# A decoder layer's attention loop in pairs of steps, with the context turned by a DMA

**Trace summary.** One profiled execution on the slowest core, in us unless ns is written; L12 is line 12 of the kernel. 1 busy time (PEld: TensorE's weight loads), 2 busy tenths in 40 slices (PEclk: granted clock), 3 DMA queues, 4 the chain that ended last, 5 costly groups with the idle time before them and its releaser, 6 DMA issues.

```text
span 909.0 us, 22741 instructions
## 1 busy us (share of the span) xinstructions
PE 718.3 (79%) x8175; PEld 409.9 (45%) x8175; DVE 646.5 (71%) x1427; ACT 539.9 (59%) x904; POOL 544.5 (60%) x707
## 2 busy tenths in 40 slices
PE   6675558889988888898889888988885885878850
PEld 3563323334434444444444444444443445768750
DVE  5659876687787787877877878777777513667675
ACT  3230302488787787787777877877863593565530
POOL 5777831264667767768676557466645373535574
PEclk9755666699999999999999999999996697999985
DMA  5000055316332463443655532524423012434552
GB/s 149 34 0 2 0 122 85 81 34 106 89 72 82 71 125 92 83 108 61 132 93 172 83 69 48 115 54 65 82 71 49 8 38 88 135 127 127 156 156 55
DMA packets 59808, 75.42 MB, mean 83 GB/s; under 512 B 7906, under 2 KB 44098, under 8 KB 59714
## 3 DMA queue, kind: packets, MB, share of 16 engines
q1 hardware_dynamic: 56642, 70.82, 34.2%
q0 software_dynamic: 3072, 3.30, 1.4%
HBM read 43.24 MB, written 20.35 MB: 70 GB/s over the span
## 4 chain that ended last, share of the span: by engine, by line
PE 48%; DVE 20%; issue 11%; POOL 10%; DVEq 4%; POOLq 2%; SPq 2%; DMA 2%; ACT 1%; ACTq 0%
PE PS L1718 14%; PE PS L1685 12%; DVE mxs L1386 11%; PE PS L1510 4%; PE PS L1701 4%; POOL rows_dram L802 3%; POOL G L808 3%; PE PS L1512 3%; PE PS L1511 3%; PE PS L1548 2%; PE PS L1607 1%; DVEq L1389 1%; PE PS L1678 1%; DVE X L1160 1%; PE PS L1590 1%
## 5 line engine op out<-in xcount | busy, mean ns | idle before, releaser
L1386 DVE TENSOR_REDUCE mxs<-PS 128x1 f32<-128x481 f32 (+1 forms) x624 | 381.9, 650 | 128.8 <-PE PS L1685 118.3
L996 ACT ACTIVATE pr<-PS 128x800 f32<-128x800 f32 (+1 forms) x384 | 310.1, 837 | 113.6 <-PE PS L1701 111.5
L1685 PE MATMUL PS<-khi,qbd 64*128 64x481 f16 (+1 forms) x576 | 192.7, 388 | 75.9 <-DVE mxs L1386 72.3
L1718 PE MATMUL PS<-pr,vs 128*18 128x200 f32 x3072 | 170.8, 341 | 0.3 <-ACT pr L996 0.3
L1701 PE MATMUL PS<-qs,ks 57*128 57x200 f16 x1536 | 166.0, 253 | 2.1 <-ACT pr L996 2.0
L1685 PEld LDWEIGHTS PS<-khi,qbd 64*128 64x128 f16 x576 | 52.2, 94 | 178.0 <-DVE mxs L1386 138.0
L727 POOL TENSOR_TENSOR klo<-exact,khi 128x361 f16<-128x361 f32 x64 | 55.8, 873 | 91.5 <-ACT exact L925 91.5
L718 POOL TENSOR_TENSOR xlo<-exact,xhi 128x512 f16<-128x512 f32 (+1 forms) x48 | 52.6, 1098 | 92.1 <-ACT exact L917 92.1
L1718 PEld LDWEIGHTS PS<-pr,vs 128*18 128x18 f32 x3072 | 71.8, 98 | 58.1 <-issue 27.6
L1701 PEld LDWEIGHTS PS<-qs,ks 57*128 57x128 f16 x1536 | 68.1, 96 | 51.6 <-issue 31.2
L1510 PE MATMUL PS<-xT,wcur 128*128 128x128 f16 x320 | 59.0, 226 | 10.9 <-issue 9.9
(11 more groups left out here) (238 smaller groups left out, 1474.8 us busy)
## 6 DMA issues: line engine op xcount, KB each, us to landing
ks<-k_dram SPq DMA_DIRECT2D x192, 90.2 KB
ct<-in_ctx SPq DMA_DIRECT2D x16, 704.0 KB
wcur<-W_all SPq DMA_DIRECT2D x40, 256.0 KB, 2.6
k_dram<-khi SPq DMA_DIRECT2D x16, 361.0 KB, 3.0
k_dram<-klo SPq DMA_DIRECT2D x16, 361.0 KB, 3.5
xt<-rows_dram SPq DMA_DIRECT2D x40, 64.0 KB, 2.0
eo_dram<-eo SPq DMA_DIRECT2D x40, 64.0 KB, 2.1
wst<-in_L_ffn_Wg SPq DMA_DIRECT2D x8, 256.0 KB, 2.8
```

Source lines behind the costliest of these rows:

```text
L996: nc.scalar.activation(pr[u % 4][0:w, :, :, :].rearrange("p g h q -> p g (h q)"), score[h][0:w], ACT.Exp, scale=SCALE).then_inc(exp_done, 1)
L1386: nc.vector.reduce_max(mxs[s][:, tile, c:c + 1], mxp[unit_slot(s, unit)][:, 0:CHW[c]], AXL.X)\
L1685: nc.tensor.matmul(dst, rows, khi[s][half, keys], start=True, stop=True).then_inc(mx_filled, 1)
L1718: last = nc.tensor.matmul(pvp[32 * c:32 * c + 2 * VW, 2 * N * h:2 * N * (h + 1)], vs[s][:, place:place + 2, :].rearrange("p g i -> p (g i) ...
```

**Old kernel.**

- time, median of 3 runs: 915.43 us (914.5 to 917.44)
- the profiled execution, its own time: 910.95 us
- its span in the trace: 909.0 us
- TensorE busy: 718.3 us (79%)
- VectorE busy: 646.5 us (71%)
- ScalarE busy: 539.9 us (59%)
- GpSimd busy: 544.5 us (60%)
- phases with all four stages: about 181 to 692 us of the span
- expert work and end: about 760 to 909 us

**Computes.**

```python
def _layernorm(x, g, b, eps=1e-05):
    mu = jnp.mean(x, axis=-1, keepdims=True)
    var = jnp.var(x, axis=-1, keepdims=True)
    return (x - mu) * jax.lax.rsqrt(var + eps) * g + b
...
    qn = _layernorm(q, qln_g, qln_b)                    # q: 16 x 100 x 128
    q_ = qn @ Wq.T
    kk = _layernorm(k, kvln_g, kvln_b) @ Wk.T           # k = v = ctx: 16 x 1444 x 128
    vv = _layernorm(v, kvln_g, kvln_b) @ Wv.T
...
    scores = jnp.einsum('bqhd,bkhd->bhqk', qh, kh) / np.sqrt(DHEAD)
    attn = jax.nn.softmax(scores, axis=-1)
    y = jnp.einsum('bhqk,bkhd->bqhd', attn, vh).reshape(b, lq, d)
    g = jax.nn.sigmoid(qn @ Wg.T + bg)
    return y * g @ Wo.T
...
    logits = flat_x @ Wr                                # 8 experts, the best 2 of each token
    top_vals, top_idx = jax.lax.top_k(logits, TOP_K)
...
...
    x = _layernorm(x + attn(x)); x = _layernorm(x + xattn(x, ctx)); x = _layernorm(x + ffn(x))
```

**Change tried.** The loop has 12 pairs of steps in place of 24 steps. In a pair TensorE does both halves' scores, a maximum unit, the values of the pair before, a maximum unit, a fill, and the remaining maximum units; the tables LATE and SOON say how many units of which batch a pair has. The three T fills (float32 transposes of the normalised context on TensorE, copied out twice by ScalarE, low part made by GpSimd) are gone: GpSimd splits the normalised context into its two float16 parts before it is turned, and SyncE issues one transposing DMA for both parts of a batch. The routing of phase 14 is spread over six pairs, its comparisons are held in float16, the norm of the tokens ahead of it moves into the pairs of phase 13, and all scatters follow the placing of the maxima.

```diff
-MX_EARLY = 16
-EXP_AT = 9
+PAIRS = STEPS // 2
+LATE = (2, 2, 3, 4, 3, 3, 4, 2, 0, 0, 0, 0)
+SOON = (0, 0, 0, 0, 0, 0, 0, 0, 4, 4, 4, 4)
 CLEAR_AT = 9
-ROWS_AT = (2, 3, 5)
-MX_FROM = 15
-GATE_AT = ((-2, 17), (-2, 21), (-1, 2), (-1, 6))
-MX_UNTIL = 15
-STATS_FROM = 5
+ROWS_AT = (1, 2, 3)
+EXP_AT = 6
+NORM_FROM = 2
+GATE_AT = ((-2, 8), (-2, 9), (-2, 10), (-2, 11))
+CONTEXT_AT = 8
 TWO_ONES = struct.unpack("<f", struct.pack("<I", 0x3C003C00))[0]
-CONTEXT_AT = 8
-
-
-
-
-FILLS = {1: "T0", 3: "T1", 5: "T2", 6: "Y0", 7: "K0", 9: "K1", 11: "K2", 12: "K3",
-         15: "G0", 18: "O0", 19: "V0", 22: "V1", 23: "V2"}
-
-
-ROUTING = {1: "X0", 2: "X1", 4: "X2", 7: "L0", 11: "P0"}
-STAGE_OF = {"T": "A", "K": "A", "V": "B", "Y": "D", "G": "D", "O": "D", "X": "R", "L": "R", "P": "R"}
+
+
+
+
+FILLS = {1: "Y0", 2: "K0", 3: "K1", 4: "K2", 5: "K3", 6: "G0", 7: "O0", 8: "V0", 9: "V1", 10: "V2"}
+
+
+ROUTING = {0: "X0", 1: "X1", 2: "X2", 3: "L0", 7: "P0"}
+STAGE_OF = {"K": "A", "V": "B", "Y": "D", "G": "D", "O": "D", "X": "R", "L": "R", "P": "R"}
 AHEAD = {"A": 2, "B": 1, "C": 0, "D": -1, "R": 0}
 
 
...
-def mx_units(u, has, units):
-
-    def late(v):
-        return MX_EARLY + min(v, MX_UNTIL) * (units - MX_EARLY) // MX_UNTIL
-
-    def first(v):
-        return max(0, v - MX_FROM) * MX_EARLY // (STEPS - MX_FROM)
-
-    found = [(1, k) for k in range(late(u), late(u + 1)) if "B" in has]
-    return found + [(2, k) for k in range(first(u), first(u + 1)) if "A" in has]
-
-
-X_FILLS = ("T0", "T1", "T2")
+def mx_units(j, has):
+
+    soon, late = sum(SOON[:j]), sum(SOON) + sum(LATE[:j])
+    found = [(1, k) for k in range(late, late + LATE[j]) if "B" in has]
+    return found + [(2, k) for k in range(soon, soon + SOON[j]) if "A" in has]
+
+
 K_FILLS = ("K0", "K1", "K2", "K3")
 
 
...
-        xn = sb("xn", [P, KT, P], stack=early)
+        xr = sb("xr", [P, 2, KT, P], F16, early)
         exact = sb("exact", [P, S], stack=early)
-        xhi, xlo, khi, klo = ([sb(n + "0", [P, S], F16, early)] for n in ("xhi", "xlo", "khi", "klo"))
+        xh = [sb("xh0", [P, 2, KT * P], F16, early)]
+        khi, klo = ([sb(n + "0", [P, S], F16, early)] for n in ("khi", "klo"))
...
+            def turn_context(batch):
+
+                n, s = num(batch), batch[1]
+                sp.wait_ge(ctx_normed, n + 1)
+                if not isinstance(n, int) or n > 1:
+                    sp.wait_ge(w_filled, w_at("V2", n - 2) + 1)
+                sp.dma_start_transpose(xh[s][:, :, :].rearrange("p a (t k) -> p (a t) k", k=P),
+                                       xr[:, :, :, :].rearrange("p a t c -> p (a t c)")).then_inc(turned[s], 16)
+
             sp.wait_ge(ct_zeroed, 1)
             load_context((0, 0))
             for dst, src in loads:
                 sp.dma_start(dst, src).then_inc(weights_in, 16)
             load_context((0, 1))
+            turn_context((0, 0))
             load_context((1, 0))
+            turn_context((0, 1))
...
             def phase(batch, has):
+                if "A" in has and (not isinstance(batch[0], int) or num(batch) >= 0):
+                    turn_context(later(batch, 2))
...
                 if not isinstance(n, int) or n > 0:
-                    pool.wait_ge(w_filled, w_at("T2", n - 1) + 1)
-                nc.gpsimd.tensor_tensor(xn[:, :, :], ct[s][:, :, :], widen(csm[:, 1, :], P, P), ALU.mult)\
-                  .then_inc(ctx_normed, 1)
+                    pool.wait_ge(turned[1 - s], 16 * (batch[0] + s))
+                nc.gpsimd.tensor_tensor(ct[s][:, :, :], ct[s][:, :, :], widen(csm[:, 1, :], P, P), ALU.mult)
+                pool.drain()
+                nc.gpsimd.tensor_copy(xr[:, 0, :, :], ct[s][:, :, :])
+                pool.drain()
+                nc.gpsimd.tensor_tensor(xr[:, 1, :, :], ct[s][:, :, :], xr[:, 0, :, :], ALU.subtract).then_inc(ctx_normed, 1)
...
-            def low_context(batch):
-
-                n, s = num(batch), batch[1]
-                for k in range(TF):
-                    pool.wait_ge(w_read, w_at(f"T{k}", n) + 1)
-                    cols = slice(4 * P * k, min(4 * P * k + 4 * P, S))
-                    nc.gpsimd.tensor_tensor(xlo[s][:, cols], exact[:, cols], xhi[s][:, cols], ALU.subtract)\
-                      .then_inc(xlo_done, 1)
-
...
-                if "A" in has and not prepared("T0", num(later(batch, 2))):
-                    low_context(later(batch, 2))
...
-                    pool.wait_ge(rows_lo, EARLY)
-                    pool.wait_ge(rows_zeroed, 32)
-                    pool.wait_ge(placed, 1)
-                    scatter(0, 0, 0)
-                    scatter(0, 0, 1)
...
                 if here == B - 2:
-                    for b in range(1, SPLIT // 2):
+                    pool.wait_ge(rows_lo, EARLY)
+                    pool.wait_ge(rows_zeroed, 32)
+                    pool.wait_ge(placed, 1)
+                    for b in range(SPLIT // 2):
                         for c in range(2):
...
-                if kind == "T":
-                    w = min(4 * P, S - 4 * P * k)
-                    cols = slice(4 * P * k, 4 * P * k + w)
+                if kind == "K":
                     if k == 0:
                         wait_past(act, klo_done, KC * n)
-                    nc.scalar.activation(xhi[s][:, cols], wk[:, 0:w], ACT.Copy)
-                    nc.scalar.activation(exact[:, cols], wk[:, 0:w], ACT.Copy).then_inc(w_read, 1)
...
 
+            def exponent_step(batch, u):
+
+                n, h, w = num(batch), u % 2, P if u // 2 < KT - 1 else LAST
+                act.wait_ge(scored, STEPS * n + u + 1)
+                wait_past(act, pv_done, KT * n + u // 2 - 1)
+                nc.scalar.activation(pr[u % 4][0:w, :, :, :].rearrange("p g h q -> p g (h q)"), score[h][0:w],
+                                     ACT.Exp, scale=SCALE).then_inc(exp_done, 1)
+
             def phase(batch, has):
-                for u in range(STEPS):
+                for j in range(PAIRS):
                     if "C" in has:
-                        n, h, w = num(batch), u % 2, P if u // 2 < KT - 1 else LAST
-                        act.wait_ge(scored, STEPS * n + u + 1)
-                        wait_past(act, pv_done, KT * n + u // 2 - 1)
-                        nc.scalar.activation(pr[u % 4][0:w, :, :, :].rearrange("p g h q -> p g (h q)"), score[h][0:w],
-                                             ACT.Exp, scale=SCALE).then_inc(exp_done, 1)
-                    name = fill_at(u, has)
-                    if name and name[0] in "TKVGX":
-                        other = later(batch, AHEAD[STAGE_OF[name[0]]])
-                        if not prepared(name, num(other)):
-                            read_work(name, other)
-                    if "R" in has and u in ROWS_AT:
-                        high_rows(ROWS_AT.index(u))
-                    if "R" in has and u == EXP_AT:
+                        exponent_step(batch, 2 * j)
+                        exponent_step(batch, 2 * j + 1)
+                    for name in (routing_at(j, has), fill_at(j, has)):
+                        if name and name[0] in "KVGX":
+                            other = later(batch, AHEAD[STAGE_OF[name[0]]])
+                            if not prepared(name, num(other)):
+                                read_work(name, other)
+                    if "R" in has and j in ROWS_AT:
+                        high_rows(ROWS_AT.index(j))
+                    if "R" in has and j == EXP_AT:
                         exponentials(0)
 
             def high_rows(k):
...
-                larger, tied = RK[0][:, 0:n, :, :], RK[1][:, 0:n, :, :]
                 nc.vector.reduce_max(rsm[:, 0, blk], LG[:, blk, :], AXL.X)
-                nc.vector.tensor_tensor(larger, other, own, ALU.is_gt)
-                nc.vector.tensor_tensor(tied, other, own, ALU.is_equal)
+                nc.vector.tensor_tensor(RK[0][:, 0:n, :, :], other, own, ALU.is_gt)
                 dve.drain()
                 nc.vector.tensor_tensor(ex[:, blk, :], LG[:, blk, :], widen(rsm[:, 0, blk], N, E), ALU.subtract)\
                   .then_inc(logits_less_max, 1)
 
+            def tied_experts(g):
+
+                blk, n = BLOCKS[g], SIZES[g]
+                shape = [N, n, E, E]
+                other, own = LG[:, blk, :].unsqueeze(2).to_broadcast(shape), LG[:, blk, :].unsqueeze(3).to_broadcast(shape)
+                tied = RK[1][:, 0:n, :, :]
+                nc.vector.tensor_tensor(tied, other, own, ALU.is_equal)
+                dve.drain()
+                nc.vector.tensor_tensor(tied, tied, before[:, :, :].unsqueeze(1).to_broadcast(shape), ALU.mult)
+                dve.drain()
+
             def count_experts(g):
 
                 blk, n = BLOCKS[g], SIZES[g]
-                larger, tied = RK[0][:, 0:n, :, :], RK[1][:, 0:n, :, :]
-                nc.vector.tensor_tensor(tied, tied, before[:, :, :].unsqueeze(1).to_broadcast([N, n, E, E]), ALU.mult)
-                dve.drain()
```

(234 more changed lines are left out.)

12 lines of the change are left out of this document (2 added, 10 removed).

**Forecast.** GpSimd's chain was taken to bound a batch at 17.5 + 13.15 + 5 = 35.7 us. Gains of 5 us (12 batches), 6 us (last three) and 5 us (routing) sum to 16 us: 899 us, range 872 to 925.

**Outcome.** The kernel now needs 0.6% less time.

The changed kernel takes 909.04 us (median of 14 runs, 903.69 to 916.54); the kernel before, run beside it, 914.66 us (910.59 to 918.10). The ratio is 0.994, with a 95% interval of 0.9918 to 0.9962: faster by 5.6 us, or 0.6%, where 16 us were forecast. The profiled executions lie close together (908.37 and 910.95 us, spans 906.6 and 909.0), so the traces show where time moved; 2.4 us of span is all the difference that they have to explain, and the 5.6 us of the medians are not split any further here.

A forecast was written before the change was run, and what follows sets the result against it.

The forecast's parts named there:

- GpSimd's chain takes over and hides what the pairs give: Steady batch: GpSimd's chain, lengthened by cast and subtraction, sets 35.7 us although the new loop alone would take 33.5 us.
- the new loop alone at 33.5 us a batch: Steady batch without GpSimd's limit: turning off TensorE saves 2.0 us, pairing removes some waits; 33.5 us instead of 36.1.
- From the end of the keys to the placed queries: GpSimd's chain after the keys' last low part: 13.15 us as before, plus 5 us for cast and subtraction.
- A batch at 35.7 us, 5 us gained over 12 batches: Steady loop: 17.5 + 13.15 + 5 = 35.7 us a batch, 0.4 us less each, 5 us over 12 batches.
- the term for the keys: Steady batch: the keys' last piece ends about 17.5 us after the scores' start, where it was 21.0 us.
- The last three batches gain 6 us and the routing in pieces 5 us: Loop's end: three batches without normalisation gain some 2 us each; routing in pieces removes 5 of 13.0 us waiting on maxima.
- The prologue (all ahead of the loop) even: Ahead of the loop: low parts go out and splits come in, taken as no gain or loss.
- The ways to slower: Keys keeping their 21.0 us, about 940 us, or a slow transposing transfer, unpriced; chance of a slower kernel 0.27.
- the keys would keep their old 21.0 us: Strongest way to slower: GpSimd's chain is then 39 us and 12 batches cost 35 us more, about 940 us.
- A late transposing transfer: Other way to slower: a slow transposing DMA would act like keys that keep their 21.0 us; no size given.

**Why the prediction was wrong in its size.**

The main cause of the outcome: the change lengthens GpSimd's chain by the split of the context, 1.46 us for the cast and 3.10 us for the subtraction of each batch, and that chain holds the next batch's first scores. The new loop is faster, but in ten of twelve batches TensorE waits 1.6 to 2.4 us (mostly 1.7) for the placed queries and then runs for some us at a granted clock of 0.50, the level of 1.2 GHz. So a batch takes 36.2 us on the average of eleven after 36.1 us before. With the subtraction left out in the loop the kernel took 868.5 us and an undisturbed batch 32.6 us; with the subtraction done twice it took 950.1 us.

The forecast was a gain of 16 us; in the traces the gain is 2.4 us. Two terms of the sum failed, by about as much. The twelve steady batches were to gain 5 us and lost 3.9; the last three batches with the routing were to gain 11 us and gained 3.7.

- *GpSimd's chain takes over and hides what the pairs give: right.* The forecast had the new loop alone at 33.5 us a batch; undisturbed it takes 32.6 us where GpSimd doesn't hold it, and 33.6 us on the average. From the end of the keys to the placed queries it had 18.15 us; the trace has 479.19 to 497.03, or 17.84 us, and 17.9 us on the average.
- *A batch at 35.7 us, 5 us gained over 12 batches: wrong, and the step that failed is the term for the keys.* The forecast let the keys end 17.5 us after the scores' start, an estimate that names no low clock behind the wait. They end 18.1 us after it on the average of the twelve batches (16.5 to 19.3), which is 7 us over the twelve. In the one batch that kept its full clock they ended after 16.5 us. Behind a wait the clock is at 0.50: values take 1.54 us instead of 0.87, scores 0.85 instead of 0.52. With matmuls that nobody reads put into the wait the clock stayed at 1.00, the keys ended after 16.5 us in nearly every batch, a batch took 34.5 us and the kernel 888.5 us, 20.5 us less. Without the low clock the forecast of 899 us would thus have been too high, not too low; the 17.5 us came near because two errors, 1 us too much at full clock and 1.6 us too little for the low clock, partly cancel. That is luck.
- *A stop that no step of the forecast has.* In one of the twelve batches TensorE stood still for 2.60 us in the middle of its scores, and the next scores came 3.4 us after their queries were ready. That is 3.4 us of the profiled execution; its cause stays open.
- *The last three batches gain 6 us and the routing in pieces 5 us: wrong, 3.7 us of the 11 came.* Cut at the copy of the weighted values that closes each batch, the first of the last four phases still normalises a context, belongs to the steady batches and loses 2.6 us (35.8 to 38.4). The next gains 1.7 us (38.2 to 36.5), about the 2 us forecast. The routing's phase gains 5.3 us (49.6 to 44.3) where 7 us were forecast, 5 for the routing and 2 as a batch: the waits of TensorE's weight loads for maxima in that region fall from 13.0 to 7.8 us. The last phase was to gain 2 us and loses 3.3 (19.5 to 22.8); this is the step that failed here, and the forecast had no row for what the scatters do to it. All scatters (GpSimd's writes of the token rows for the experts) now stand behind the placing of the maxima on GpSimd; TensorE waits 2.66 us there for the gated values, which GpSimd makes between scatters, and before the change it didn't wait for them. That these scatters are the cause of the whole 3.3 us was read from the traces and not tried.
- *The prologue (all ahead of the loop) even: nearly.* Up to the first batch's close the change gains 2.4 us.
- *The ways to slower.* That the keys would keep their old 21.0 us did not come: 18.1 us. A late transposing transfer was not met in this kernel, but it is close. Moving the placed maxima ahead of the split made the transfer late, the first matmuls of the keys waited 2.4 to 3.6 us for it in nearly every batch, and the kernel took 919.8 us. The order of GpSimd's work is a choice between two waits as long as the split is there.
- *The whole change against its split.* A stand-in for the split, 4.85 us more of GpSimd in the old loop's chain, took the old kernel to 973.4 us, 59 us more. The pairs, the transposes and their low parts taken off, and the pieces of the routing give all of that back and 5.6 us more. What each of these gives alone was not measured.

The Trainium skill (Advanced Engine Details and Errata, "X-Bar Transpose (TRN2)") expects 350 to 400 GB/s of a transposing DMA. One batch's two parts are 2 x 12 x 128 x 128 x 2 bytes, 786 KB, which by that page I estimate at 2.0 to 2.2 us; in the trace such a transfer took 5.5 us from issue to landing (the median of 16), 143 GB/s with all fixed costs in it. The measurement decides: it is the 5.5 us, 7.0 us in the kernel with the maxima placed ahead of the split, that must fit between GpSimd's split and the first key fill.

**What to carry to other kernels.**

Before work is moved from a busy engine to one with a lower busy share, follow the idle engine's own chain to what waits for its end: here GpSimd was busy 60% of the span, and its chain had 1.9 us of slack in a batch of 36 us. Where a trace shows a lower granted clock behind TensorE's waits, price a new wait as the wait plus the slower matmuls behind it; here these were some 1.7 and 1.6 us a batch. A loop that is bound by such a chain is tested cheaply from both ends: lengthen the chain by a known time, and take the same time out.

**What the hardware showed that was not expected.**

- An idle time of mostly 1.6 to 1.7 us ahead of the scores, behind a last pair with short gaps between its matmuls (0.73 us the longest), was followed by a granted clock of 0.50; putting 1.9 us of matmuls into it kept the clock at 1.00 for the whole steady stretch and was worth 20.5 us. One batch that idled only 0.70 us ahead of its scores kept its clock, and the old loop, with gaps of up to 0.83 us, kept 1.00 for all its steady batches.
- In the middle of one batch of the kernel after, TensorE stood still for 2.60 us between two matmuls of one group of scores, at 416.07 us, with nothing in the trace to wait for; the granted clock behind it was 0.50 and that batch took 40.2 us. The traces of all four variants of the changed kernel have one or two such stops, of 1.2 to 3.5 us; neither the kernel before nor the old loop with the longer chain has one of 0.9 us or more in its steady batches. So only the kernels that turn the context by a transposing DMA have them; whether that transfer is the cause was not tried.
